# Transposed attention scores in three fp32r passes, q rounded by ScalarE and its remainder taken by VectorE from PSUM, the argmax in the gate's PSUM bank

**Trace summary.** The page is one execution under the profiler, slowest core; times in us unless marked ns, Lnnn a source line. Parts: engine busy times, 40 slices in busy tenths (PEclk is TensorE's granted clock), DMA queues, the critical chain, the costliest instruction groups (busy, mean ns, idle before and its releaser), DMA issues.

```text
span 346.5 us, 6989 instructions
## 1 busy us (share of the span) xinstructions
PE 311.3 (90%) x2700; PEld 230.7 (67%) x2700; DVE 287.4 (83%) x616; ACT 177.5 (51%) x275; POOL 189.4 (55%) x226
## 2 busy tenths in 40 slices
PE   1688889789999999999999999999999999799980
PEld 1573464556679657876779577966787578667980
DVE  2776898998789898989898998988797967689866
ACT  1354725626743676268644784377425753267400
POOL 0263202671584399628882699528962976173043
PEclk9999899999999999999999999999999999899997
DMA  7852200020020010200120010001000010001003
GB/s 225 239 117 72 78 0 3 0 77 3 2 78 0 2 61 2 78 1 8 58 76 2 1 62 2 0 3 51 11 2 1 3 62 0 0 2 61 3 0 121
DMA packets 20570, 13.53 MB, mean 39 GB/s; under 512 B 10097, under 2 KB 20282, under 8 KB 20538
## 3 DMA queue, kind: packets, MB, share of 16 engines
q1 hardware_dynamic: 18898, 12.53, 12.2%
q10 hardware_dynamic: 1640, 0.57, 0.7%
HBM read 8.90 MB, written 4.19 MB: 38 GB/s over the span
## 4 chain that ended last, share of the span: by engine, by line
PE 76%; DVE 14%; ACT 4%; issue 2%; DMA 2%; POOL 1%; DVEq 0%; SPq 0%; ACTq 0%; POOLq 0%
PE ps L433 16%; PE ps L438 7%; PE ps L599 7%; PE ps L681 6%; PE ps L686 5%; PE ps L682 5%; PE ps L556 5%; PE ps L581 4%; PE ps L575 4%; DVE osb L1180 3%; PE ps L663 2%; PE ps L648 2%; PE ps L559 2%; PE ps L492 2%; DVE st L1103 2%
## 5 line engine op out<-in xcount | busy, mean ns | idle before, releaser
L1454 POOL TENSOR_TENSOR rs<-ve,halfneg 128x4 f32<-128x4 f32 x24 | 26.9, 1120 | 98.0 <-DVE ve L1119 98.0
L867 ACT ACTIVATE e<-ps 128x1024 f32<-128x1024 f32 x32 | 31.1, 1024 | 16.6 <-PE ps L563 16.6
L1156 DVE TENSOR_REDUCE mx<-ps 128x16 f32<-128x1024 f32 x32 | 38.0, 1214 | 0.3 <-PE ps L531 0.3
L681 PE MATMUL ps<-w2h,hmh 128*128 128x256 f32 (+1 forms) x140 | 35.6, 289 | 0.0
L682 PE MATMUL ps<-w2l,hmh 128*128 128x256 f32 (+1 forms) x140 | 34.7, 283 | 0.0
L1511 POOL TENSOR_TENSOR hml<-hs,hmh 128x512 fp32r<-128x512 f32 x24 | 30.2, 1272 | 7.8 <-ACT hmh L928 7.7
L599 PE MATMUL ps<-wo,osb 128*128 128x256 f32 x128 | 31.3, 390 | 2.0 <-DVE osb L1180 2.0
L1500 POOL TENSOR_TENSOR y<-xh2f,gms 128x256 f32<-128x256 f32 x28 | 22.2, 824 | 17.4 <-DVE xh2f L1128 17.4
L918 ACT ACTIVATE hs<-ps,b1s 128x512 f32<-128x512 f32 x28 | 19.3, 690 | 22.6 <-PE ps L438 22.5
L433 PE MATMUL ps<-xmh,w1h 128*128 128x512 f32 x80 | 27.7, 428 | 3.0 <-DVE xmh L1231 2.2
L892 ACT ACTIVATE xh<-x,vb,rs 128x256 f32<-128x256 f32 x24 | 12.5, 591 | 32.4 <-POOL vb L1467 32.4
(11 more groups left out here) (163 smaller groups left out, 791.8 us busy)
## 6 DMA issues: line engine op xcount, KB each, us to landing
xin<-in_x SPq DMA_DIRECT2D x8, 512.0 KB, 3.7
out<-y SPq DMA_DIRECT2D x7, 512.0 KB, 2.9
min_<-in_mask_Bx1xSxS_ik SPq DMA_DIRECT2D x8, 128.0 KB, 4.2
hs<-in_L_ffn_W SPq DMA_DIRECT2D x2, 288.0 KB
y<-in_constants SPq DMA_DIRECT2D x1, 512.0 KB, 10.1
hs<-in_L_ffn_W SPq DMA_DIRECT2D x1, 512.0 KB
out<-xin SPq DMA_DIRECT2D x2, 256.0 KB, 2.2
cst<-in_constants SPq DMA_DIRECT2D x1, 384.0 KB, 6.7
```

Source lines behind the costliest of these rows:

```text
L681: nc.tensor.matmul(o, L.hi(m, r)[:, ks], w2h[0:r, m, :], start=(m == 0), stop=False)
L867: nc.scalar.activation(e[:, 2 * i:2 * i + 2, :], ps[:, bank:bank + 2, :], ACT.Exp).then_inc(s_e, 1)
L1156: v.tensor_reduce(mx[:, k, :].rearrange("p (a h) -> p a h", a=2), ps[:, bank:bank + 2, :].rearrange("p a (h s) -> p a h s", s=SK), AX.X, A ...
L1454: g.tensor_tensor(ln[7][:, :], ln[6][:, :], halfneg[:, :], ALU.pow).then_inc(s_r, 1)
```

**Timings so far.**

| what | value |
|---|---|
| time, median of 3 runs | 348.46 us (346.28 to 348.83) |
| the profiled execution: time, span | 348.3 us, 346.5 us |
| busy share PE, DVE, ACT, POOL | 90%, 83%, 51%, 55% |
| granted TensorE clock, mean | 0.983 of full |
| chain that ended last: PE, DVE, ACT | 76%, 14%, 4% |
| share of that chain on the fp32 products of L556 | 5% |
| busy time of L556, 128 records | 19.1 us |
| the longest block of L556, in the chain at 32.12 us | 2.04 us for 8 records |
| argmax steps on SBUF operands alone, L1257 and L1259 | 797 ns and 959 ns each |
| start of the attention product L575 in the steady chunk shown | 203.61 us |
| end of VectorE's two rounding copies of q in that chunk | 204.72 us |

**Task.**

```python
def attention(query, key, value, mask, Wq, bq, Wk, bk, Wv, bv, Wo, bo):   # D_K = 16, H = 16
    q, k, v = query @ Wq + bq, key @ Wk + bk, value @ Wv + bv
    q = q.reshape(b, s, H, D_K).transpose(0, 2, 1, 3)
    scores = jnp.einsum('bhqd,bkd->bhqk', q, k) / jnp.sqrt(jnp.float32(D_K))
    scores = jnp.where(mask == 0, jnp.float32(-1000000000.0), scores)
    x = jnp.einsum('bhqk,bkd->bhqd', jax.nn.softmax(scores, axis=-1), v)
    return x.transpose(0, 2, 1, 3).reshape(b, s, H * D_K) @ Wo + bo

def ffn(x, mix_kernel, W1, b1, W2, b2, Wo1, bo1, Wo2, bo2, gamma, beta):   # 9 paths, inner width 64
    x_mixed = _mix(x, mix_kernel)             # three taps along the sequence
    h = jnp.einsum('bsd,pdm->bspm', x_mixed, W1) + b1
    stacked_paths = jnp.einsum('bspm,pmd->bspd', h, W2) + b2
    scores = jnp.tanh(x_mixed @ Wo1 + bo1) @ Wo2 + bo2
    weights = jax.nn.one_hot(jnp.argmax(scores, axis=-1), 9)
    return _layernorm(x + jnp.einsum('bspd,bsp->bsd', stacked_paths, weights), gamma, beta)

x = x + attention(_layernorm(x), ctx_1024, ctx_1024, mask, ...)
x = x + ffn(_layernorm(x), ...)
```

**Patch.** The keys for the transposed scores are built three times by GpSimd: whole (`kst`), rounded to fp32r (`ksth`) and the remainder (`kstl`). The four fp32 products of a block become twelve fp32r ones: rounded keys with rounded q, remainder with rounded q, rounded keys with q's remainder. ScalarE writes q from PSUM with rounding, directly as `qr`, and VectorE forms the remainder `ql` from PSUM, the bias and `qr`; the plain copy `q` is gone, and waits on it become waits on `qr` or `ql`. On VectorE this stands between the two halves of the mixing of the feed-forward layer, where the rounding stood behind both. The argmax leaves its sums and products in the gate's PSUM bank, and the bank is free when the index is found.

```diff
@@ -133,7 +132,8 @@
         vall = sb("vall", [P, B, DK])
 
         kmx = sb("kmx", [P, 4 * SK], F32R)
-        kst = sb("kst", [P, 2 * SK])
+
+        kst, ksth, kstl = sb("kst", [P, 2 * SK]), sb("ksth", [P, 2 * SK], F32R), sb("kstl", [P, 2 * SK], F32R)
         vd = sb("vd", [P, 2 * DK])
...
@@ -150,8 +150,8 @@
         ln3 = ln_buffers("3")
         xh1 = sb("xh1", [P, NT, D])
         xTh, xTl = sb("xTh", [P, KD, CH], F32R), sb("xTl", [P, KD, CH], F32R)
-        q = sb("q", [P, KD, CH])
-        qr = sb("qr", [P, KD, CH], F32R)
+
+        qr, ql = sb("qr", [P, KD, CH], F32R), sb("ql", [P, KD, CH], F32R)
         mx = sb("mx", [P, NT, H])
         nm = sb("nm", [P, NT, 4, 2 * H], BF16)
...
         rDs = sb("rDs", [P, P], F32R)
@@ -181,9 +182,7 @@
 
         w2_32 = hs_flat[:, KD * NM * P:KD * NM * P + NM * D].rearrange("p (m n) -> p m n", m=NM)
         thT = sb("thT", [P, CH])
-        gs = sb("gs", [P, NT, NPATH])
         gmax = sb("gmax", [P, NT])
-        cand = sb("cand", [P, NT, NPATH])
         gidx = sb("gidx", [P, NT])
...
         oh = sb("oh", [P, NT, DM], BF16)
@@ -228,7 +227,8 @@
         s_mb, s_xb = sem("mask_bias"), sem("x_plus_bo")
         s_mTp, s_mT = sem("maskT_in_psum"), sem("maskT_copied")
         s_xTp, s_xTh, s_xTl = sem("xT_in_psum"), sem("xT_hi"), sem("xT_lo")
-        s_qp, s_q, s_qr = sem("q_in_psum"), sem("q_copied"), sem("q_rounded")
+        s_qp, s_qr, s_ql = sem("q_in_psum"), sem("q_rounded"), sem("q_remainder")
+        s_kr = sem("keys_rounded_and_whole")
         s_sn, s_mx = sem("scores_for_max"), sem("max_taken")
         s_nmh, s_nm = sem("negmax_hi"), sem("negmax_split")
         s_nTp, s_nT = sem("negmaxT_in_psum"), sem("negmaxT_copied")
...
@@ -483,8 +483,7 @@
                 pe.wait_ge(s_ln1, at(b, NJ, j + 1))
                 if mask_bank == 2:
                     pe.wait_ge(s_nT, at(b, NJ, j))
-                pe.wait_ge(s_q, at(b, NJ * KD, j * KD))
-                pe.wait_ge(s_qr, at(b, NJ, j))
+                pe.wait_ge(s_ql, at(b, NJ * KD, j * KD))
                 for c in range(KD):
                     if bank == 0:
...
@@ -509,7 +508,7 @@
 
 
                 if k == 0:
-                    pe.wait_ge(s_qr, at(b, NJ, j + 1))
+                    pe.wait_ge(s_qr, at(b, NJ * KD, (j + 1) * KD))
                     pe.wait_ge(s_km, at(b, 3, 1))
                     pe.wait_ge(s_mT, at(b, NJ, j + 1))
...
@@ -547,13 +546,17 @@
                         pe.wait_ge(s_mT, at(b, NJ, j + 2))
                     else:
                         pe.wait_ge(s_nT, at(b, NJ, j + 1))
-                    pe.wait_ge(s_q, at(b, NJ * KD, (j + 1) * KD))
+                    pe.wait_ge(s_ql, at(b, NJ * KD, (j + 1) * KD))
                     pe.wait_ge(s_km, at(b, 3, 2))
                     pe.wait_ge(s_mx, at(b, NJ * NT, (j + 1) * NT))
                 for g in range(4):
                     if t and g % 2 == 0:
                         pe.wait_ge(s_e, at(b, NJ * 4, j * 4 + g // 2 + 1))
-                    nc.tensor.matmul(ps[:, 2 + g, :], kst[quarter(g), :], q[quarter(g), t, :], start=True, stop=False)
+                    nc.tensor.matmul(ps[:, 2 + g, :], ksth[quarter(g), :], qr[quarter(g), t, :], start=True, stop=False)
+                for g in range(4):
+                    nc.tensor.matmul(ps[:, 2 + g, :], kstl[quarter(g), :], qr[quarter(g), t, :], start=False, stop=False)
+                for g in range(4):
+                    nc.tensor.matmul(ps[:, 2 + g, :], ksth[quarter(g), :], ql[quarter(g), t, :], start=False, stop=False)
                 for g in (0, 2, 1, 3):
                     r = half_rows(g // 2)
...
@@ -566,7 +569,7 @@
             def pv(b, j, front, f):
                 pe.wait_ge(s_km, at(b, 3, 3))
                 if front and f:
-                    pe.wait_ge(s_q, at(b, NJ * KD, (j + 2) * KD))
+                    pe.wait_ge(s_ql, at(b, NJ * KD, (j + 2) * KD))
                 else:
                     pe.wait_ge(s_x2T, at(b, NJ * KD, j * KD))
...
@@ -852,7 +855,7 @@
                 act.wait_ge(s_st, at(b, NJ * NPAIR, j * NPAIR))
                 for m in range(KD):
                     act.wait_ge(s_qp, at(b, NJ * KD, j * KD + m + 1))
-                    nc.scalar.activation(q[:, m, :], ps[:, bank + m, :], ACT.Identity, bias=bqs[:, m:m + 1]).then_inc(s_q, 1)
+                    nc.scalar.activation(qr[:, m, :], ps[:, bank + m, :], ACT.Identity, bias=bqs[:, m:m + 1]).then_inc(s_qr, 1)
 
...
                     a = v.tensor_tensor(xTl[:, c, :], ps[:, bank + c, :], xTh[:, c, :].bitcast(F32), ALU.subtract)
                 a.then_inc(s_xTl, 1)
 
-            def q_round(b, j):
+            def q_lo(b, j, bank):
+                if (b, j) == (0, 0):
+                    dve.wait_ge(s_bq, 16)
                 for m in range(KD):
-                    dve.wait_ge(s_q, at(b, NJ * KD, j * KD + m + 1))
-                    a = v.tensor_copy(qr[:, m, :], q[:, m, :])
-                a.then_inc(s_qr, 1)
+                    dve.wait_ge(s_qr, at(b, NJ * KD, j * KD + m + 1))
+                    v.scalar_tensor_tensor(out=ql[:, m, :], in0=ps[:, bank + m, :], scalar=bqs[:, m:m + 1],
+                                           in1=qr[:, m, :].bitcast(F32), op0=ALU.add, op1=ALU.subtract).then_inc(s_ql, 1)
 
...
@@ -1192,10 +1197,10 @@
                 if half:
                     variance(ln2, (s_ln2s, s_ln2h, s_ln2p, s_ln2v), c, 2 * c, -1.0)
 
-            def mix(b, j, last, sems):
+            def mix(b, j, last, sems, parts):
 
                 dve.wait_ge(s_x2T, at(b, NJ * KD, (j + 1) * KD))
...
                                            in1=xm[:, c, m], op0=ALU.mult, op1=ALU.add).then_inc(sems[2], 1)
 
-            def second_mix(b):
-                mix(b, 1, CH, (s_mix1, s_mix2, s_xm))
-
-            def early_mix(b):
-
-                mix(b, 0, CH - 1, (s_early1, s_early2, s_early))
+            def second_mix(b, parts=range(KD)):
+                mix(b, 1, CH, (s_mix1, s_mix2, s_xm), parts)
+
+            def early_mix(b, parts=range(KD)):
+
+                mix(b, 0, CH - 1, (s_early1, s_early2, s_early), parts)
 
...
@@ -1243,23 +1248,25 @@
                 bank = L.bank(j, "gate")
                 c = at(b, NJ, j + 1)
                 dve.wait_ge(L.s_f, L.filled(b, j, "gate"))
-                v.tensor_tensor(gs[:, :, :], ps[:, bank, 0:NT * NPATH].rearrange("p (k n) -> p k n", n=NPATH),
-                                bo2s[:, :].rearrange("p (k n) -> p k n", k=1).broadcast_to([P, NT, NPATH]),
-                                ALU.add).then_inc(L.s_fv, 1)
-                dve.wait_ge(L.s_fv, L.read_by_dve(b, j, 1))
-                v.tensor_reduce(gmax[:, :], gs[:, :, :], AX.X, ALU.max).then_inc(s_gmax, 1)
+
+                scores, found = [ps[:, bank, i * NT * NPATH:(i + 1) * NT * NPATH].rearrange("p (k n) -> p k n", n=NPATH)
+                                 for i in range(2)]
+                v.tensor_tensor(scores, scores, bo2s[:, :].rearrange("p (k n) -> p k n", k=1).broadcast_to([P, NT, NPATH]),
+                                ALU.add).then_inc(s_gsum, 1)
+                dve.wait_ge(s_gsum, c)
+                v.tensor_reduce(gmax[:, :], scores, AX.X, ALU.max).then_inc(s_gmax, 1)
                 dve.wait_ge(s_gmax, c)
                 iota = cst[:, C_IO:C_IO + NPATH].rearrange("p (k n) -> p k n", k=1).broadcast_to([P, NT, NPATH])
 
                 def per_tile(t):
                     return t[:, :].rearrange("p (k n) -> p k n", n=1).broadcast_to([P, NT, NPATH])
 
-                v.tensor_tensor(cand[:, :, :], gs[:, :, :], per_tile(gmax), ALU.is_ge).then_inc(s_gcand, 1)
+                v.tensor_tensor(found, scores, per_tile(gmax), ALU.is_ge).then_inc(s_gcand, 1)
                 dve.wait_ge(s_gcand, at(b, 2 * NJ, 2 * j + 1))
-                v.tensor_tensor(gs[:, :, :], cand[:, :, :], iota, ALU.mult).then_inc(s_gcand, 1)
+                v.tensor_tensor(found, found, iota, ALU.mult).then_inc(s_gcand, 1)
                 dve.wait_ge(s_gcand, at(b, 2 * NJ, 2 * j + 2))
-                v.tensor_reduce(gidx[:, :], gs[:, :, :], AX.X, ALU.min).then_inc(s_gidx, 1)
-                dve.wait_ge(s_gidx, c)
+                v.tensor_reduce(gidx[:, :], found, AX.X, ALU.min).then_inc(L.s_fv, 1)
+                dve.wait_ge(L.s_fv, L.read_by_dve(b, j, 1))
                 v.tensor_tensor(oh[:, :, 0:NPATH], iota, per_tile(gidx), ALU.is_equal).then_inc(s_oh, 1)
 
...
@@ -1309,12 +1316,17 @@
                 elif late:
                     dve.wait_ge(s_wf, 16 * WF_LOADS)
                     early_mix(late[0])
+
                 if f and f[1] == 0:
-                    second_mix(f[0])
+                    second_mix(f[0], (0,))
                 if f and n[1] == NJ - 1:
-                    early_mix(n[0])
+                    early_mix(n[0], (0,))
                 if front:
-                    q_round(*front)
+                    q_lo(*front, 0 if f else 6)
+                if f and f[1] == 0:
+                    second_mix(f[0], (1,))
```

(17 more changed lines are left out.)

**Outcome.** The edit hardly moved the run time (-0.39%).

The changed kernel takes 346.46 us (median of 20 runs, 345.33 to 347.39); the kernel before took 347.94 us (median of 20, 346.1 to 350.0). The ratio is 0.9961, with a 95% interval of 0.9944 to 0.9979: faster by 1.4 us (0.4%), where 5 us were forecast. The time lies inside the forecast's range, 340.5 to 346.8 us, near its upper end; the saving is less than a third of the forecast one.

The account below looks back on a forecast made before the run. TensorE was taken as the limit, the chain of waits passing through it almost without a gap. The sum: 348.5 - 4.8 + 0.2, and some 0.5 for the first slow block, gives 343.4 us; range 340.5 to 346.8 us.

Parts of the forecast that it names:

- the forecast 4.8: TensorE's blocks of transposed scores: 0.3 us less for each of 16 blocks, 4.8 us in all.
- a part of it may be lost: First chunks, where the exponentials set the pace: some of the 4.8 us may not be gained; no size given.
- The price of a block: Transposed scores on TensorE: 1.07 us for four fp32 products becomes 0.75 to 0.8 us for twelve fp32r ones.
- That four row groups overlap in fp32r: TensorE: four 32-row fp32r products on different row groups overlap, so one pass takes about 0.23 us, three 0.70.
- overlap in pairs alone: Strongest way to slower: a TensorE block takes 1.38 us, 5 us more in all, time 353.5 us; chance of slower 0.06.
- That nearly all of TensorE's time in the blocks counts: In steady chunks the chain of waits goes through TensorE almost without a gap; 16 blocks bring 4.8 us.
- extra 0.5 us for the first slow block: The block that took 2.04 us at the start gives more back, some 0.5 us.
- The remainder of q on VectorE: Rounding of q (475 ns, 16 times) becomes a subtraction from PSUM of about 686 ns, 3.4 us more VectorE work.
- the attention product's wait: TensorE's new wait for q's remainder is met narrowly: remainder ends near 202.8, product starts at 203.0.
- The place of the remainder: On VectorE, between the halves of the mixing, the remainder ends near 202.8, a half of the mixing and more earlier.
- counts nearly nothing: VectorE 7 us lighter, argmax in PSUM saving about 1.3 us in each of eight chunks; these steps end in time today.

**Why the prediction was right in direction and wrong in size.**

**Main cause.** The kernel works through eight chunks of 512 tokens; the fourth to the seventh, each 37.7 us long, are called steady here. The change was forecast to save 5 us and saved 1.4 (ratio 0.9961, 0.9944 to 0.9979). The direction was right. Two steps failed. Each of the sixteen blocks of transposed scores, two in each of eight chunks, became 0.17 to 0.18 us shorter and not 0.3, which leaves 2.8 us of the forecast 4.8. And only 1.7 us of these 2.8 reached the end of the kernel, because in the first three chunks and in the fifth VectorE and ScalarE set a part of the time. The forecast had counted every block and wrote only that "a part of it may be lost". A third term was not in it at all: at the start the change costs 0.3 us on GpSimd.

**The price of a block, mis-sized.** The four fp32 products took 1.07 us and the twelve fp32r ones were put at 0.75 to 0.8 us, three passes at 0.23 us and little more for the first. The trace has 0.43, 0.24 and 0.23 us, 0.90 in all. The 0.2 us on top of the first pass could be read before the change. Of products over all 128 rows, four behind row-tiled ones take 1.12 to 1.14 us where others take 0.93. And an fp32 record takes about twice an fp32r one: for 256 columns over all rows 0.24 us (1.92 us for eight) against 0.12. Eight fp32 records of 512 columns on four row groups are two in sequence, by this some 0.85 to 0.9 us as an estimate; the block took 1.07, about 0.2 more. Both kernels pay 0.2 us on entering the products over 32 rows and 0.2 on leaving them, and only what lies between can shrink. The Trainium skill, TensorEngine Tiling (Array Packing), section Key Properties, says that changing the tiling mode drains TensorE; the 0.2 us at each change fit that, though no run separates such a drain from another cost of a first product.

**That four row groups overlap in fp32r: right.** Four 32-row products of 512 columns took 0.23 to 0.24 us together in the second and third pass. The way to a slower kernel named in the forecast, overlap in pairs alone with 1.38 us a block, did not come about. The same section of that page says that different tiles can run their products in parallel, and these rows agree.

**That nearly all of TensorE's time in the blocks counts: wrong.** In the fourth, sixth, seventh and eighth chunk the two blocks brought 0.34 to 0.36 us, all that they had. In the fifth they brought 0.06, in the first three 0.10, 0.00 and 0.16. In the third, one block stands in the chain of waits and the other lies beside ScalarE's exponentials and its copy of q. The forecast's extra 0.5 us for the first slow block is in this: the block had taken 2.04 us, and it still took 1.98 from its first product to its last, because the second half of its first pass waited 0.42 us for an exponential and the other two passes come behind it. With two of the three passes left out, 7.4 us of TensorE's work in all, the median time was 344.44 us, 2.3 us less still by the ratios and 3.9 us in a single execution at a like granted clock (span 340.7 us at 0.982, against 344.6 to 345.1 at 0.983). In the trace with one pass the attention product starts 0.10 us after VectorE's remainder of q ends, and TensorE idles 0.6 to 0.8 us before it in three of four steady chunks. In the changed kernel it starts 0.34 us after that end in two of these chunks and 0.14 in the third. So TensorE could give up about 0.24 us more a chunk there, and 0.04 in the third, before the new wait would stop it. TensorE's share of the chain of waits, 76% before, told that it sets the pace, not by how much it does.

**The remainder of q on VectorE: right in its price, right as a small cost.** It was put at about 686 ns and took 741. Without it, at the same number of products, the kernel took 345.31 us, 0.6 us less by the ratios; at a like granted clock the two kernels have spans of 343.45 and 343.5 us. In the traces one chunk, the fifth, is 0.3 us shorter without it, which these executions don't resolve. There the remainder stands ahead of the second half of the mixing; ScalarE, in its program's order, rounds that half before it normalises x and copies the attention product, waited 2.43 us for it (0.39 without the remainder), and its next hidden values then came last for TensorE. The forecast looked for the cost at the attention product's wait and found it met. It was met; the cost came through the mixing half that had been moved back.

**The place of the remainder: a condition that the forecast gave as a narrow margin, and it was.** It had the remainder end at 202.8 us and the attention product start at 203.0. In the trace it ends at 203.19 and the product starts at 203.53. With the remainder behind both halves of the mixing instead, the kernel took 355.98 us (ratio 1.0246): TensorE idled 1.84 us before the attention product in one chunk, and the granted clock then stood at 0.50 to 0.56 for 3 us, which cost about as much again.

**The keys on GpSimd: a cost that the forecast left out.** The keys are built three times where they were built once, and a step of the first normalisation stands behind them on GpSimd. From the landing of the first input to the product that transposes the first negated maxima the changed kernel needs 22.45 us, the kernel before 22.12. Gains of 1.36 us in the first seven chunks and 0.36 in the eighth, less this 0.33, come to 1.39 us, close to the measured 1.4.

**The argmax: "counts nearly nothing" was wrong as soon as the rest was there.** Alone, on the kernel before, it made no measurable difference (ratio 1.0009, 0.9979 to 1.0039), as the forecast argued: the argmax ended in time. But the changed kernel with the old argmax took 348.3 us (ratio 1.0032, 1.0 to 1.0064), against 0.9961 with the new one. That is 2.5 us by the ratios and 1.6 us at a like granted clock, the 0.8 us that each of two steady chunks is longer. In the one looked at, the reciprocal of the denominators, which follows the argmax on VectorE, starts 1.7 us later within the chunk than in the changed kernel, and TensorE waits 0.8 us for what comes of it. In the kernel before, the same reciprocal left TensorE 0.6 us to spare. The shorter blocks take 0.35 us of that. Another 1.0 us goes because VectorE reaches the argmax 0.2 us later in the chunk and its steps take 0.8 us longer beside GpSimd, whose instructions now begin at the same time (1.30, 1.21 and 0.66 us for 0.99, 1.21 and 0.20 before). The forecast asked of each part whether it lies on the path today; the parts draw on one spare time, and together they use it up. That the bank of the gate scores is now free only when the argmax has found its index was held to cost nothing; TensorE waited for it once, 0.2 us near the end.

**Why the argmax is short in PSUM.** Both of its slow steps had all their operands in SBUF in the kernel before. In the trace of the changed kernel with the old argmax they took 1.30 and 1.21 us in one chunk (205.99 to 207.29 and 207.32 to 208.53), for 36 elements, while two GpSimd instructions ran from 205.95 to 208.49. In two other chunks of that trace GpSimd had nothing under way when they started, and they took 0.20 us each, as steps of the same size with an operand in PSUM always did, GpSimd busy or not. So it is GpSimd's work at the same time that makes them long, and not SBUF alone. The Trainium skill, SBUF — State Buffer, section Who interferes with whom, says that a VectorE instruction with two SBUF inputs contends with a GpSimd instruction that reads SBUF; these rows agree. Of the four steady chunks, the two with the short steps are the two that lose nothing with the old argmax.

What stays open: what holds the second chunk, which is 24.0 to 24.1 us long with the fp32 products, with three passes, with one, and without the remainder; and when the granted clock falls, which moves single executions by more than the change is worth.

**What to carry to other kernels.**

Split the time of a short block into what scales with its work and what entering and leaving it costs, from rows of the same trace, before taking a ratio on it. Where one engine holds most of the chain, look for how far the next wait is behind it in each stage: the gain of a stage ends there. Judge parts of a change that draw on the same spare time together: one may be worth nothing alone and all of the gain beside the other. And where a gain is below 1%, compare executions at the same mean granted clock.

**What the runs showed of the hardware.**

- A change between products over all rows and products over 32 rows costs TensorE 0.2 us each way: the first fp32r pass over four row groups took 0.43 us, the next two 0.24 and 0.23, and four full products right behind took 1.12 us where others took 0.93.
- An idle TensorE of 1.84 us was followed by 3 us of half clock (1.2 for 2.4 GHz) in the kernel with the remainder behind the mixing; idle times of 0.62 and 0.81 us at the same place, in the kernel with one pass, were followed by the full clock. An idle time of 2.2 us near the end was followed by half clock in the profiled execution of the kernel before and by none in that of the changed one: the same gap may cost 1.5 us or nothing.
- A VectorE instruction on 36 elements took 0.20 us with an operand in PSUM. With both inputs in SBUF it took 0.20 us too while GpSimd had nothing under way, and up to 1.3 us beside a busy GpSimd.
